# Keys of the earlier edges written by ScalarE, a third buffer in the node stage, a fourth in the projections, and one 512-column product for the edge attributes

## The diff under test

There are five parts. In a block step `key_2` is no longer made, the constant `earlier` goes, and ScalarE writes the keys of the not later edges into `known` (18 small copies, the rest stays at -1), so that VectorE needs one comparison instead of a comparison and a multiplication. In the node stage `cg` has three buffers and the inverse root two, and the orders of ScalarE and VectorE within a step are changed. In the projections `q3st` has four buffers, its stores are issued ahead of the others, and TensorE runs `own_cross` one group later. The weights' signs are applied earlier in phase one. In phase two one product of up to 512 columns brings in the attributes of four column blocks instead of four products of 128.

```diff
-                earlier = in_x1.take(TG * TPB * 2).rearrange("p (g t u) -> p g t u", g=TG, t=TPB)
+                known = in_x1.take(TG * TPB * 2).rearrange("p (g t u) -> p g t u", g=TG, t=TPB)
...
+                q3st.append(in_x1f.take(6 * D).bitcast(BF16).rearrange("p (b m d) -> p b m d", b=4, m=3))
+                q3_sent = q3_out + [S["pf_in"]]
...
+                        if i >= 2:
+                            g, w = i - 2, in_group[i - 2]
+                            put(sp, S["low"], 2 * g + 2)
+                            sp.dma_start(q3_dram[:, 4 * g:4 * g + w, :, :], q3st[g % 4][:, 0:w, :, :]).then_inc(q3_sent[g % 4], 16)
...
-                    pe.wait_ge(S["dve_start"], COUNTED)
-                    nc.tensor.matmul(pbk[:, 0:B], onesb[:], count_b[:], start=True, stop=True).then_inc(S["pe_start"], 1)
...
                     for g in range(13):
+                        if g == 2:
+                            pe.wait_ge(S["dve_start"], COUNTED)
+                            nc.tensor.matmul(pbk[:, 0:B], onesb[:], count_b[:], start=True, stop=True).then_inc(S["pe_start"], 1)
+                        if g >= 2:
+                            own_cross(g - 2)
                         project(g, g % 2, g - 1 if g >= 2 else 0)
-                        if g >= 1:
-                            own_cross(g - 1)
+                    own_cross(11)
                     own_cross(12)
...
+                            if g >= 4:
+                                act.wait_ge(q3_sent[g % 4], 16 * (g // 4))
+                            nc.scalar.activation(q3st[g % 4][:, 0:w, 0, :], qst[u][:, 0:w, :], ACT.Copy).then_inc(S["hi"], 1)
...
                         if bkt:
+                            act.wait_ge(S["key_ready"], s + 1)
+                            for g in range(TG):
+                                n = 2 * g + 1
+                                nc.scalar.activation(known[:, g, 0:n, :], key[:, 0:n].unsqueeze(2).to_broadcast([P, n, 2]), ACT.Copy)
+                            odd = known.rearrange("p g t u -> p (g t u)")[:, 3::2 * TPB + 4]
+                            nc.scalar.activation(odd, key[:].rearrange("p (g u) -> p u g", u=2)[:, 1, :], ACT.Copy).then_inc(S["known_ready"], 1)
                             act.wait_ge(S["base_ready"], s + 1)
                             nc.scalar.activation(base_2[:], pbk[:, BASE:BASE + B].unsqueeze(2).to_broadcast([P, B, 2]), ACT.Copy).then_inc(S["based"], 1)
                         if h_:
...
+                    link(V.memset(known, -1.0))
...
+                    dve.wait_ge(S["weights_in"], 16 * len(loads))
+                    link(V.tensor_scalar(sgn[:], vec[:, 1, :], 0.0, 2.0, ALU.is_ge, ALU.mult))
+                    link(V.tensor_scalar(sgn[:], sgn[:], -1.0, None, ALU.add))
+                    both_sgn = sgn[:].unsqueeze(1).to_broadcast([P, 2, D])
+                    link(V.tensor_tensor(w1[:], w1[:], both_sgn, ALU.mult))
+                    link(V.tensor_tensor(vec[:, 0, :], vec[:, 0, :], sgn[:], ALU.mult))
+                    V.memset(dummy[:], 0.0).then_inc(S["dve_start"], 1)
...
-                            V.scalar_tensor_tensor(out=key[:], in0=rec[u][:, 1, :], scalar=block, in1=rec[u][:, 0, :], op0=ALU.is_equal, op1=ALU.mult)
-                            twice = lambda f: rec[u][:, f, :].unsqueeze(2).to_broadcast([P, TPB, 2])
-                            keyed = mark(V.scalar_tensor_tensor(out=key_2[:], in0=twice(1), scalar=block, in1=twice(0), op0=ALU.is_equal, op1=ALU.mult))
-                            after(keyed)
+                            V.scalar_tensor_tensor(out=key[:], in0=rec[u][:, 1, :], scalar=block, in1=rec[u][:, 0, :], op0=ALU.is_equal, op1=ALU.mult).then_inc(S["key_ready"], 1)
+                            dve.wait_ge(S["key_ready"], s + 1)
                             pairs = key[:].rearrange("p (g u) -> p g u", u=2).unsqueeze(2)
                             dims = [P, TG, B, 2]
                             V.tensor_tensor(hot_p, iota_blk[:].unsqueeze(1).to_broadcast(dims), pairs.to_broadcast(dims), ALU.is_equal).then_inc(S["hot_ready"], 1)
-                            dims = [P, TG, TPB, 2]
-                            same = mark(V.tensor_tensor(sel[:, :, B:SEL, :], key_2[:].unsqueeze(1).to_broadcast(dims), pairs.to_broadcast(dims), ALU.is_equal))
...
                             if not (isinstance(s, int) and s == 0):
                                 dve.wait_ge(S["prod_used"], s)
                             for f in range(4):
                                 product(f)
-                            after(same)
-                            counted = mark(V.tensor_tensor(sel[:, :, B:SEL, :], sel[:, :, B:SEL, :], earlier, ALU.mult))
+                            dve.wait_ge(S["known_ready"], s + 1)
+                            counted = mark(V.tensor_tensor(sel[:, :, B:SEL, :], known, pairs.to_broadcast([P, TG, TPB, 2]), ALU.is_equal))
                             for f in range(4, 8):
...
+                        w = len(group(g))
+                        nc.tensor.matmul(bank[:, 0:w * P], at_rows[u][:, g, :], wvb[:, 0:w, :].rearrange("p k d -> p (k d)"), start=True, stop=False)
                         for k, c in enumerate(group(g)):
-                            nc.tensor.matmul(bank[:, k * P:(k + 1) * P], at_rows[u][:, g, :], wvb[:, k, :], start=True, stop=False)
                             at = (c - 4 * QUARTERS[q][0]) * P
                             p_b = p3[:, b:b + 1, :, :] if isinstance(b, int) else p3[:, bass.ds(b, 1), :, :]
                             for m3 in range(3):
                                 nc.tensor.matmul(bank[:, k * P:(k + 1) * P], T[q][:, 0, at:at + P], p_b[:, :, m3, :].rearrange("p a d -> p (a d)"), start=False, stop=False)
                             for m3 in range(3):
-                                last = nc.tensor.matmul(bank[:, k * P:(k + 1) * P], T[q][:, 1, at:at + P], q3[:, c, m3, :], start=False, stop=m3 == 2)
+                                last = nc.tensor.matmul(bank[:, k * P:(k + 1) * P], T[q][:, 1, at:at + P], q3[:, c, m3, :], start=False, stop=m3 == 2 and k == w - 1)
                         last.then_inc(S["mm_done"], 1)
...
+            cg = [early_g[:, ROWS - 1536 + u * 1024:ROWS - 512 + u * 1024].rearrange("p (b d) -> p b d", b=4) for u in range(3)]
+            sm = [sb(f"sm{u}", [P, 4]) for u in range(6)]; r_inv = [sm[4], sb("r_inv", [P, 4])]; ssq = [sb(f"ssq{u}", [P, 4]) for u in range(2)]
...
                 for s in range(15):
+                    if 0 <= s - 2:
+                        j, nb = s - 2, group_of[s - 2]
+                        act.wait_ge(S["g_res"], j + 1)
+                        nc.scalar.activation(g3[0][:, 4 * j:4 * j + nb, 1, :], gb[:, 0:nb, :], ACT.Copy).then_inc(S["g_mid"], 1)
+                    if 0 <= s - 1 < 13:
+                        act.wait_ge(S["ln_ask"], s)
+                        nc.scalar.activation(sm[3][:], sm[2][:], ACT.Sqrt).then_inc(S["ln_root"], 1)
                     if s < 13:
-                        u = s % 2
                         act.wait_ge(S["cg_taken"], s + 1)
                         if s >= 1:
                             act.wait_ge(S["c_squared"], s)
                         for m in range(group_of[s]):
-                            last = nc.scalar.activation(tsq[:, m, :], cg[u][:, m, 0:D], ACT.Square, accum_out=ssq[u][:, m:m + 1])
+                            last = nc.scalar.activation(tsq[:, m, :], cg[s % 3][:, m, 0:D], ACT.Square, accum_out=ssq[s % 2][:, m:m + 1])
                         last.then_inc(S["c_squared"], 1)
-                    if 0 <= s - 1 < 13:
-                        act.wait_ge(S["ln_ask"], s)
-                        nc.scalar.activation(sm[3][:], sm[2][:], ACT.Sqrt).then_inc(S["ln_root"], 1)
-                    if 0 <= s - 2:
-                        j, nb = s - 2, group_of[s - 2]
-                        act.wait_ge(S["g_res"], j + 1)
-                        nc.scalar.activation(g3[0][:, 4 * j:4 * j + nb, 1, :], gb[:, 0:nb, :], ACT.Copy).then_inc(S["g_mid"], 1)
                     if s + 2 < 13:
                         kept(s + 2)
                     if 0 <= s - 1 < 13:
-                        j, nb, u = s - 1, group_of[s - 1], (s - 1) % 2
+                        j, nb = s - 1, group_of[s - 1]
                         act.wait_ge(S["ga_made"], j + 1)
                         nc.scalar.activation(g3[0][:, 4 * j:4 * j + nb, 0, :], ga[:, 0:nb, :], ACT.Copy).then_inc(S["g_hi"], 1)
                         for m in range(nb):
-                            last = nc.scalar.activation(x1[:, 4 * j + m, :], cg[u][:, m, 0:D], ACT.Copy, scale=sm[4][:, m:m + 1])
+                            last = nc.scalar.activation(x1[:, 4 * j + m, :], cg[j % 3][:, m, 0:D], ACT.Copy, scale=r_inv[j % 2][:, m:m + 1])
                         last.then_inc(S["x1_made"], 1)
 
                 def post(c, j, nb):
...
-                    if j >= 2:
-                        dve.wait_ge(S["x1_made"], j - 1)
```

(18 more changed lines are left out.)

## The program it belongs to

```python
def layer0(x, row, col, attr):                  # row, col = src, dst
    h = concat(x[row], x[col], attr) @ W1 + b1
    h = relu(batch_norm(h) * gamma + beta)      # mean and variance over the edges
    msgs = h @ W2 + b2
    return segment_sum(msgs, row) / (count(row) + 1) + x

def layer1(x, src, dst):                        # self loops added to src, dst
    norm = dinv[src] * dinv[dst]                # dinv = rsqrt(in-degree)
    conv = lambda h, W, b: segment_sum((h @ W)[src] * norm, dst) + b
    h = relu(conv(x, W0, b0)); h = relu(conv(h, W1, b1))
    return conv(h, W2, b2)

x = layernorm(x + layer0(x, src, dst, edge_attr_2))
x = layernorm(x + layer1(x, src, dst))
```

## The kernel as it stood

| what | value |
|---|---|
| median of 3 runs | 4016.34 us (4011.32 to 4021.29) |
| the profiled execution's own time, its span | 4023.21 us, 4021.3 us |
| PE, PEld, DVE, ACT, POOL busy, of the span | 94%, 69%, 65%, 32%, 1% |
| mean granted TensorE clock | 0.98 of full speed |
| projections begin, first step of the blocks | about 42 us, about 100 us |
| node stage | about 2697 to 2803 us |

### Profiler output for the unedited kernel

How to read it: one execution, slowest core, us unless ns; L and a number is a source line. 1 busy time by engine, 2 the same in 40 slices (tenths; PEclk the granted TensorE clock), 3 DMA queues, 4 the chain that set the end, 5 groups by cost and what they waited for, 6 DMA issues and landing times.

```text
span 4021.3 us, 106978 instructions
## 1 busy us (share of the span) xinstructions
PE 3787.2 (94%) x44274; PEld 2777.1 (69%) x44274; DVE 2611.3 (65%) x3706; ACT 1302.5 (32%) x2645; POOL 55.8 (1%) x53
## 2 busy tenths in 40 slices
PE   3699999999998799999999999995999999999999
PEld 3487887787786688888888888883444444444444
DVE  6999999999994588888888888875111101111122
ACT  5244444444443355554555455544000000000000
POOL 0000000000000000000000000000000000000000
PEclk9899999999998899999999999997999999999999
DMA  6123222222224633333333333332666566656664
GB/s 235 51 82 96 83 81 94 84 82 90 88 82 154 101 131 131 123 129 128 123 131 131 120 131 127 124 136 71 197 197 195 186 202 195 197 179 209 208 209 137
DMA packets 397856, 547.84 MB, mean 136 GB/s; under 512 B 175759, under 2 KB 335256, under 8 KB 390584
## 3 DMA queue, kind: packets, MB, share of 16 engines
q1 hardware_dynamic: 391000, 537.80, 42.2%
q10 hardware_dynamic: 6624, 6.42, 0.5%
HBM read 434.64 MB, written 109.53 MB: 135 GB/s over the span
## 4 chain that ended last, share of the span: by engine, by line
PE 65%; DVE 23%; issue 8%; DMA 2%; ACT 1%; SPq 1%; DVEq 0%; ACTq 0%
PE py L1571 29%; PE ph L1288 10%; PE ph L1290 10%; PE pSum L1304 10%; DVE prod_raw L1109 8%; DVE ring_raw L1082 7%; PE ph L1284 3%; DVE q L1134 1%; DVE q L1137 1%; DVE q L1129 1%; DVE rank L1144 1%; DVE q L1139 1%; PE pY L831 1%; SPq L1238 1%; PE pg L1559 1%
## 5 line engine op out<-in xcount | busy, mean ns | idle before, releaser
L1571 PE MATMUL py<-ring_raw,p 128*128 128x512 bf16 (+1 forms) x3822 | 786.4, 368 | 23.7 <-DVE dummy L1732 21.7
L1290 PE MATMUL ph<-q,prod_raw 128*128 128x128 bf16 x7056 | 781.1, 220 | 1.4 <-issue 1.4
L1288 PE MATMUL ph<-p,prod_raw 128*128 (+1 forms) x7056 | 780.6, 220 | 0.0
L1571 PEld LDWEIGHTS py<-ring_raw,p 128*128 128x128 bf16 x3822 | 362.8, 98 | 438.9 <-DVE dummy L1732 22.1
L1339 ACT ACTIVATE x<-ph 128x512 bf16<-128x512 f32 x588 | 351.1, 597 | 675.6 <-PE ph L1290 667.5
L1284 PE MATMUL ph<-wvb,x 128*128 128x128 bf16 x2352 | 515.6, 219 | 20.9 <-DVE prod_raw L1419 11.9
L1431 DVE SCALAR_TENSOR_TENSOR ring_raw<-ph,x 128x512 f32<-128x512 f32 x588 | 404.0, 687 | 185.2 <-ACT x L1339 178.8
L1288 PEld LDWEIGHTS ph<-p,prod_raw 128*128 128x128 bf16 x7056 | 494.2, 98 | 42.1 <-issue 3.0
L1304 PE MATMUL pSum<-x,ring_raw 128*128 128x384 bf16 x2401 | 499.6, 327 | 6.1 <-DVE x L1436 6.1
L831 PE MATMUL pY<-p,ring_raw 128*128 128x128 bf16 x7203 | 501.0, 219 | 0.5 <-issue 0.5
L1290 PEld LDWEIGHTS ph<-q,prod_raw 128*128 128x128 bf16 x7056 | 495.5, 98 | 1.5 <-issue 1.5
(11 more groups left out here) (314 smaller groups left out, 3937.9 us busy)
## 6 DMA issues: line engine op xcount, KB each, us to landing
ring_raw<-at_dram SPq DMA_DIRECT2D x252, 896.0 KB, 4.8
prod_raw<-lrow_dram SPq DMA_DIRECT2D x147, 768.0 KB, 4.2
at_dram<-ring_raw SPq DMA_DIRECT2D x49, 1568.0 KB, 5.6
prod_raw<-lrow_dram SPq DMA_DIRECT2D x49, 832.0 KB, 4.4
arow_dram<-x SPq DMA_DIRECT2D x147, 73.5 KB
x<-arow_dram SPq DMA_DIRECT2D x147, 54.0 KB
q<-q_dram SPq DMA_DIRECT2D x1, 4704.0 KB, 25.6
ring_raw<-at_dram SPq DMA_DIRECT2D x21, 224.0 KB, 2.5
```

The costliest lines, as they stand in the source:

```text
L1288: nc.tensor.matmul(bank[:, k * P:(k + 1) * P], T[q][:, 0, at:at + P], p_b[:, :, m3, :].rearrange("p a d -> p (a d)"), start=False, stop=False)
L1290: last = nc.tensor.matmul(bank[:, k * P:(k + 1) * P], T[q][:, 1, at:at + P], q3[:, c, m3, :], start=False, stop=m3 == 2)
L1571: last = nc.tensor.matmul(py[par][:, 0:w], g3[c % 2][:, 7 * i + m, k, :], ring[i][:, 0:w // P, m, :], start=i == m == k == 0, stop=i == m ...
```

## A guess before measuring

VectorE and TensorE were taken to share the limit in block steps, one serial round to set the node stage; gains of 30, 28, 6 and 3 us sum to 67 us, giving 3950 us, between 3918 and 3990.

## Measured

Change in run time: -1.6%.

The changed kernel takes 3951.45 us (median of four runs; 3948.34 to 3952.04), the kernel before 4015.89 us (a fourth run is added to the three above). The ratio is 0.9837, with a 95% interval of 0.982 to 0.9855: 64 us less.

What follows compares the result with a forecast made beforehand.

Steps and rivals of the forecast that it cites:

- The two small terms: Projections, waits for a store buffer go, 6 us; phase two, merged attribute product, 3 us.
- Block steps: Block steps: VectorE loses about 0.9 us, TensorE then becomes the limit; 0.65 us times 47 steps, 30 us gained.
- TensorE's slack: Block steps: TensorE waits only 0.79 us in a step, for the one-hot of the keys.
- ScalarE's copies: Block steps: 18 small copies take about 1.7 us and finish during VectorE's first four products.
- the way to the other side: Block steps: copies of 3.6 us and up stall TensorE, steps grow 1.1 us, kernel about 4031 us; slower given 0.03.
- Node stage: Node stage: third buffer frees the next mixing result from the scaling; step 8.04 to 5.7 us, 12 steps, 28 us.
- Projections: Projections: waits of 1.32 us for a store buffer go and some slack is hidden; 6 us gained.
- Attribute product: Phase two: merged attribute product keeps its columns, which already stream back to back; 3 us gained.

## Afterwards

### Why the prediction was right

3950 us had been forecast, between 3918 and 3990; 3951.45 was measured. The main cause is that two repeated rounds became shorter. A step over one of the 49 destination blocks, which VectorE's work had set, went from 23.27 to 22.6 us as VectorE lost one of its two passes over 1,156 elements and the doubled key, and a group of the node stage went from 8.04 to 5.43 us. In the two traces this is 31.5 us for the block steps and 29.0 for the node stage. With the block steps alone put back the kernel took 3978.9 us and lost 32 us of its gain of 64; with the node stage alone put back it took 3980.2 us and lost 33, each with about 9 us either way. The two small terms, forecast at 9 us and about 5 in the traces, are below that, and no run has them alone.

**Block steps, 30 us forecast for 31.5.** The argument was that VectorE would lose about 0.9 us a step, but that TensorE waited only 0.79 us in a step, so that the gain stops at TensorE's slack. That held: the step became 0.7 us shorter, for 0.65 forecast. When VectorE's remaining comparison was cut from 0.75 to 0.19 us besides, the kernel stayed where it was (3948.6 us, ratio to before 0.9839 instead of 0.9837), the step stayed at 22.6 us, and VectorE waited 0.55 to 0.79 us for TensorE instead. What VectorE lost was a little less than forecast: from the key to the start of its first products it takes 1.34 us instead of 2.08, 0.74 us less. The comparison that stood between the one-hot of the keys and these products had hidden part of the wait for the one-hot's result: without it the products start 0.55 us sooner behind the one-hot, and it had taken up 0.67 us. As TensorE sets the step, this cost nothing.

**ScalarE's copies, mis-sized but without effect.** The change gives ScalarE 18 small copies in each block step. 1.7 us had been forecast for them, from two small instructions that started 0.05 us apart; 17 of them take 2.15 us. Those two had read PSUM, and the new copies read SBUF and are longer. The Trainium skill, "Perfetto Trace Analysis", section "Optimizing Scalar/DVE Operations", gives the data-access overhead of each ScalarE instruction as about 93 ns on SBUF and about 51 ns on PSUM. The trace agrees with both: 0.05 us between two starts with PSUM sources, and 2.04 us for 17 starts of copies with 2 to 66 elements, or 0.12 us a copy, elements included. The difference stayed free because the place had just enough room. With 13 more copies, 3.6 us of them in a row, each step grew by 1.27 us over the changed kernel's, and the kernel took 4017.5 us in one run, which gives back all of the gain. The prediction had named just this, copies of 3.6 us in a row, as the way to the other side: steps 1.1 us longer than before and 4031 us. The stall was real, but smaller: the steps were 23.9 us, 0.65 us longer than before, and the kernel no more than level with it.

**Node stage, 28 us forecast for 29.0.** The group step was forecast at 5.7 us, an estimate given without its working, and came out at 5.43. The reason given, that a third buffer for the mixing result frees the next one from the scaling, was half of it. With the buffer alone (and the second inverse root) the step was 6.14 us and the stage 19.9 us shorter than before; with the new orders of ScalarE and VectorE and two buffers it was 5.99 us and 23.4. The new orders take the squares and the second split on ScalarE out of the round. The prediction put the whole effect on the buffer; only the two together give 5.43. That its 28 us came out so near is in part luck: the buffer that it argued from gives about 20 by itself, and the orders, which it did not weigh, the rest.

**Projections, 6 us forecast for 3.2.** In the projections of the nodes at the start, ScalarE's waits for a store buffer (4.3 us in all) went, and the stretch from the first projection to the first key shrank by 5.0 us. What the prediction left out is the price of moving the signs forward: VectorE then stands 4.76 us waiting for the weights' DMA ahead of work that needs no weights, and the first projection comes 1.8 us later. This is read from the two traces; no run has the signs put back alone.

**Attribute product, 3 us forecast for about 2.** In phase two, from the first to the last use of one bank, `pS`, over 48 blocks, it is 1314.0 us before and 1312.0 after. One product now has the 512 columns that four had, so, as the prediction argued, only the gaps between them can go. The Trainium skill, "TensorE: Matmul & The Clock Gate", section "Back-to-back issue gap", gives about 2.5 ns for each isolated matmul beside its columns, at the full clock; three fewer in 576 groups would by that be an estimated 4 us. The trace shows the 2 us above, which is within what two executions of unchanged stages differ by (3.2 us in the convolutions), so no run here settles this small term. The whole stretch from the last slot product to phase three is 4.9 us shorter; where the rest of that comes from is not shown.

### What to carry to other kernels

Where two engines are both busy for almost the whole of a step, take as the gain from the one the slack of the other, the wait that the trace shows in a step, and not the time that was removed; then relieve the first engine once more to see whether the limit has really moved. Work that is handed to a half-idle engine is free only if it fits ahead of what that engine must do next for the limiting one: here there was 0.2 us or less of room in front of the evacuations, though ScalarE stood idle for almost 6 us in a row behind them. In a serial round over three engines, look at the order of each engine's own instructions before buying a buffer: here the order alone gave 23.4 of 29.0 us, and the buffer alone 19.9.

### What had not been expected of the hardware

ScalarE's tiny copies differ, it seems, by where they read: two with 7 and 1 elements a partition from PSUM started 0.05 us apart, and 17 from SBUF, with 34 elements on average, 0.12 us apart. In the kernel after, a copy of 98 elements from PSUM took 0.13 us to the next start and one of 17 elements from SBUF 0.11. The types differ too (float32 from PSUM, bfloat16 from SBUF), and no run parts the two.

TensorE's granted clock, as a mean over the node stage, was 0.80 of full speed in the kernel before (2700 to 2805 us, matmuls busy for 56% of it) and 0.91 in the kernel after (2657 to 2736 us, busy for 65%); with the old round put back it was 0.80 again. In slices of 4 us the kernel after keeps the full level, 2.4 GHz, as long as groups are mixed, to about 2718 us, and stands at half, 1.2 GHz, from 2722 us, when the matmuls of the stage have ended. In the kernel before it is at half for some groups as well, as from 2758 to 2762 us, after a slice in which TensorE was busy for 0.3 of 4 us. A group of the kernel before took the same 8.04 us either way, so there the lower clock cost the round nothing.
